# RWKV stage of a hybrid model: a group's head products, normalisation and output move to later turns of the software pipeline

### What does this kernel compute?

```python
x = L0_attn_a_x                                             # 32 sequences of 256 tokens, 128 features, f32
x = x + _L0_attn_a_ref(_layernorm(x, axis=-1), ...)         # the stage that changes
x = x + _L0_ffn_ref(_layernorm(x, axis=-1), ...)            # seven more blocks follow, unchanged
...
def _L0_attn_a_ref(x, mu_x, W_x1, W_x2, x_bias, W_r, W_w1, W_w2, b_w2, W_k, W_v, W_g, u, gn_w, gn_b, W_o):
    shifted = jnp.pad(x, ((0, 0), (1, 0), (0, 0)))[:, :T]
    delta = shifted - x
    low = jnp.tanh((x + delta * mu_x) @ W_x1).reshape(B, T, 5, PROJ_LR)
    mus = jnp.einsum('blnr,dnr->blnd', low, W_x2) + x_bias
    xr, xw, xk, xv, xg = [x + delta * mus[:, :, i] for i in range(5)]
    r = (xr @ W_r).reshape(B, T, N_HEADS, HEAD_QK)
    w = (jnp.tanh(xw @ W_w1) @ W_w2 + b_w2).reshape(B, T, N_HEADS, HEAD_QK)
    k = (xk @ W_k).reshape(B, T, N_HEADS, HEAD_QK)
    v = (xv @ W_v).reshape(B, T, N_HEADS, HEAD_V)
    g = xg @ W_g
    w = -jnp.exp(w)
    def step(S, inp):
        r_t, k_t, v_t, w_t = inp
        o_t = jnp.einsum('bhk,bhkv->bhv', r_t, S) + jnp.einsum('bhk,hk,bhk,bhv->bhv', r_t, u, k_t, v_t)
        S = jnp.exp(w_t)[..., None] * S + k_t[..., :, None] * v_t[..., None, :]
        return (S, o_t)
    ...
    mean = o.mean(-1, keepdims=True)
    var = o.var(-1, keepdims=True)
    o = ((o - mean) * jax.lax.rsqrt(var + EPS)).reshape(B, T, VAL_DIM)
    o = (o * gn_w + gn_b) * (g * jax.nn.sigmoid(g))
    return o @ W_o
```

### What does the change do?

`rS` gets a second buffer and `gg` a third. TensorE does `heads(g-1)` behind the values of g and the mixes of g+1 and `out(g-2)` just ahead of it; `turn_back` moves behind the receptance product. `low1` moves from bank 4 to bank 0. VectorE opens a turn with `gated(g-2)`, does the residual of g-2 among the scans, and the variance and normalisation of g-1 behind them; the loops of VectorE and TensorE get one turn more. ScalarE squares, roots and scales group g-1 in one turn.

```diff
--- before.py
+++ after.py
@@ -305,11 +305,11 @@
         dec = sb("dec", [P, 2, GW])
         kv = sb("kv", [P, VQ, GW])
         S = sb("S", [P, VQ, 2, T + 1])
-        rS = sb("rS", [P, VQ, GW])
+        rS = sb("rS", [P, 2, VQ, GW])
         ruk = sb("ruk", [HK, GW])
         cv = sb("cv", [P, GW])
         th = sb("th", [P, GW])
-        gg = sb("gg", [P, 2, GW])
+        gg = sb("gg", [P, 3, GW])
         sq = sb("sq", [P, GT * HA, VD])
         ss = sb("ss", [P, GT * HA])
         ve = sb("ve", [P, GT * HA])
@@ -333,7 +333,7 @@
         NORM = 5
         ORDER = (1, 3, 2, 4, 0)
         BANK = {"m0": 0, "m1": 1, "m2": 2, "m3": 3, "m4": 0, "w": 0, "vv": 1, "gate": 2, "c": 3, "low0": 3,
-                "turn": 4, "nT": 4, "y": 4, "low1": 4}
+                "turn": 4, "nT": 4, "y": 4, "low1": 0}
         at = {name: bank[:, b, :] for name, b in BANK.items()}
         at["tw"] = at["r"] = vp[:, 0, :]
         at["k"] = vp[:, 1, :]
@@ -418,8 +418,8 @@
 
             def gate(p):
                 dve.wait_ge(s["th_done"], p + 1)
-                at_least(dve, s["z_done"], p - 1)
-                nc.vector.scalar_tensor_tensor(out=gg[:, p % 2, :], in0=th[:], scalar=1.0, in1=at["gate"],
+                at_least(dve, s["z_done"], p - 2)
+                nc.vector.scalar_tensor_tensor(out=gg[:, p % 3, :], in0=th[:], scalar=1.0, in1=at["gate"],
                                                op0=ALU.add, op1=ALU.mult).then_inc(s["gg_done"], 1)
 
             def variance(p):
@@ -448,47 +448,48 @@
                 dve.wait_ge(s["nt_out"], p + 1)
                 dve.wait_ge(s["gg_done"], p + 1)
                 at_least(dve, s["y_done"], p)
-                nc.vector.tensor_tensor(z[:], nt[:], gg[:, p % 2, :], ALU.mult).then_inc(s["z_done"], 1)
+                nc.vector.tensor_tensor(z[:], nt[:], gg[:, p % 3, :], ALU.mult).then_inc(s["z_done"], 1)
 
             def residual(p):
                 dve.wait_ge(s["y_done"], p + 1)
                 xg = k.X[:, p * GT:(p + 1) * GT, :].rearrange("p a b -> p (a b)")
                 nc.vector.tensor_tensor(xg, at["y"], xg, ALU.add).then_inc(s["res_done"], 1)
 
-            for g in range(-3, NG + 1):
+            for g in range(-3, NG + 2):
+                if has(g - 2):
+                    gated(g - 2)
                 if has(g):
                     for v in range(VQ):
                         outer(g, v)
                 if has(g + 1):
                     mix_out(g + 1, 0)
                     mix_out(g + 1, 1)
-                if has(g - 1):
-                    variance(g - 1)
                 if has(g):
+                    scan(g, 0)
                     bonus_key(g)
-                    scan(g, 0)
                 if has(g + 1):
                     mix_out(g + 1, 2)
-                if has(g - 1):
-                    normalise(g - 1)
-                if has(g + 1):
                     mix_out(g + 1, 3)
                     mix_out(g + 1, 4)
                 if has(g):
-                    for v in range(1, VQ):
-                        scan(g, v)
+                    scan(g, 1)
+                if has(g - 2):
+                    residual(g - 2)
+                if has(g):
+                    scan(g, 2)
+                    scan(g, 3)
                 if has(g - 1):
-                    gated(g - 1)
+                    variance(g - 1)
+                if has(g + 2):
+                    mix_in(g + 2)
+                if has(g - 1):
+                    normalise(g - 1)
+                if has(g + 3):
+                    moments(g + 3)
+                if has(g + 1):
+                    gate(g + 1)
                 if has(g):
                     bonus_value(g)
-                if has(g + 2):
-                    mix_in(g + 2)
-                if has(g + 1):
-                    gate(g + 1)
-                if has(g - 1):
-                    residual(g - 1)
-                if has(g + 3):
-                    moments(g + 3)
             dve.wait_ge(s["res_done"], NG)
 
         @block.gpsimd
@@ -518,8 +519,8 @@
                 pool.wait_ge(s["scan_done"], VD * p + 2 * v + 2)
                 if v == 0:
                     pool.wait_ge(s["r_out"], p + 1)
-                    at_least(pool, s["oc_done"], p)
-                nc.gpsimd.tensor_tensor(seq(rS[:, v, :]), S[:, v, :, 0:T], seq(rr[:, p % 2, :]), ALU.mult).then_inc(s["rs_done"], 1)
+                    at_least(pool, s["oc_done"], p - 1)
+                nc.gpsimd.tensor_tensor(seq(rS[:, p % 2, v, :]), S[:, v, :, 0:T], seq(rr[:, p % 2, :]), ALU.mult).then_inc(s["rs_done"], 1)
 
             for g in range(-3, NG + 1):
                 if has(g + 1):
@@ -529,11 +530,13 @@
                     read(g, 0)
                 if has(g + 1):
                     add_x(g + 1, 3)
+                if has(g):
+                    read(g, 1)
+                    read(g, 2)
                 if has(g + 2):
                     difference(g + 2)
                 if has(g):
-                    for v in range(1, VQ):
-                        read(g, v)
+                    read(g, 3)
                 if has(g + 3):
                     inverse(g + 3)
 
@@ -553,7 +556,6 @@
                 i = ORDER[j]
                 if j == 0:
                     pe.wait_ge(s["low_out"], 2 * p + 2)
-                    at_least(pe, s["ew_done"], p)
                 elif j == 1:
                     at_least(pe, s["vv_out"], p)
                 elif j == 2:
@@ -565,7 +567,7 @@
 
             def turn_in(p):
                 pe.wait_ge(s["xn_done"], p + 1)
-                at_least(pe, s["low_out"], 2 * p)
+                at_least(pe, s["res_done"], p - 3)
                 for i in range(GT):
                     mm = nc.tensor.transpose(at["turn"][:, i * P:(i + 1) * P], k.xn[:, p % 2, i, :], k.ident[:])
                 mm.then_inc(s["turned"], 1)
@@ -635,7 +637,7 @@
                 for v in range(VQ):
                     pe.wait_ge(s["rs_done"], VQ * p + v + 1)
                     for i in range(GT):
-                        nc.tensor.matmul(oc[:, i, :], lhsT=rS[:, v, i * P:(i + 1) * P], rhs=w["a_sel"][:, v, :],
+                        nc.tensor.matmul(oc[:, i, :], lhsT=rS[:, p % 2, v, i * P:(i + 1) * P], rhs=w["a_sel"][:, v, :],
                                          start=(v == 0 and i == 0), stop=False, skip_group_check=True)
                 pe.wait_ge(s["cv_done"], p + 1)
                 for i in range(GT):
@@ -647,25 +649,25 @@
                 pe.wait_ge(s["xm_done"], p + 1)
                 at_least(pe, s["cv_done"], p - 1)
                 nc.tensor.matmul(at["low0"], lhsT=w["a_wx1"][:, 0:P], rhs=xm[:], start=True, stop=True).then_inc(s["low_done"], 1)
-                at_least(pe, s["res_done"], p - 2)
-                pe.wait_ge(s["xT_ready"], p + 1)
+                at_least(pe, s["ew_done"], p)
                 nc.tensor.matmul(at["low1"], lhsT=w["a_wx1"][:, 32:32 + P], rhs=xm[:], start=True, stop=True).then_inc(s["low_done"], 1)
 
-            for g in range(-3, NG + 1):
+            for g in range(-3, NG + 2):
                 if has(g):
                     for v in range(VQ):
                         values(g, v)
                 if has(g + 1):
                     for j in range(5):
                         mixes(g + 1, j)
+                if has(g - 2):
+                    out(g - 2)
+                if has(g - 1):
+                    heads(g - 1)
                 if has(g + 2):
                     turn_in(g + 2)
                 if has(g + 1):
                     decay_low(g + 1)
                     plain_value(g + 1)
-                if has(g - 1):
-                    turn_back(g - 1)
-                if has(g + 1):
                     key(g + 1)
                     decay(g + 1)
                     gate(g + 1)
@@ -674,9 +676,7 @@
                 if has(g + 1):
                     receptance(g + 1)
                 if has(g - 1):
-                    out(g - 1)
-                if has(g):
-                    heads(g)
+                    turn_back(g - 1)
                 if has(g + 2):
                     low_rank(g + 2)
 
@@ -758,14 +758,14 @@
 
             for g in range(-3, NG + 1):
                 if has(g - 1):
-                    root(g - 1)
+                    square(g - 1)
                 if has(g + 2):
                     evac(g + 2)
                 if has(g + 1):
                     decay_low(g + 1)
                     plain_value(g + 1)
                 if has(g - 1):
-                    affine(g - 1)
+                    root(g - 1)
                 if has(g + 1):
                     key(g + 1)
                     decay(g + 1)
@@ -773,8 +773,8 @@
                     receptance(g + 1)
                 if has(g + 3):
                     layernorm(g + 3)
-                if has(g):
-                    square(g)
+                if has(g - 1):
+                    affine(g - 1)
                 if has(g + 2):
                     low_rank(g + 2, 0)
```

### What does the profiler show before the change?

The page is one execution under the profiler, slowest core; times in us unless marked ns, Lnnn a source line. Parts: engine busy times, 40 slices in busy tenths (PEclk is TensorE's granted clock), DMA queues, the critical chain, the costliest instruction groups (busy, mean ns, idle before and its releaser), DMA issues. The chain is left out here.

```text
span 3610.3 us, 49465 instructions
## 1 busy us (share of the span) xinstructions
PE 3125.8 (87%) x16500; PEld 2058.4 (57%) x16500; DVE 2380.7 (66%) x5557; ACT 1703.2 (47%) x3659; POOL 1192.1 (33%) x1204
## 2 busy tenths in 40 slices
PE   6999964999872999997579996788979999999989
PEld 3454454888631444444568885687735555555557
DVE  5887775444595777775844444003479999999964
ACT  2434322333232799997133332212446666666644
POOL 3444331000132677775110001101224444444432
PEclk9999966999986999999589996557989999999999
DMA  3000012111032111101221100000000000000001
GB/s 109 1 1 1 1 35 69 36 36 34 16 112 78 29 29 29 30 26 39 60 73 36 45 1 1 0 0 26 1 1 1 1 1 1 1 1 1 1 4 44
DMA packets 106556, 91.24 MB, mean 25 GB/s; under 512 B 15501, under 2 KB 96147, under 8 KB 104000
## 3 DMA queue, kind: packets, MB, share of 16 engines
q1 hardware_dynamic: 104928, 87.25, 7.6%
q10 hardware_dynamic: 1376, 0.82, 0.1%
HBM read 57.60 MB, written 30.15 MB: 24 GB/s over the span
## 5 line engine op out<-in xcount | busy, mean ns | idle before, releaser
L2328 ACT ACTIVATE m_x_hT<-m_x_hid,wm_b 128x260 f32<-128x260 f32 x512 | 242.8, 478 | 436.3 <-PE m_x_hid L2250 436.3
L1326 POOL TENSOR_TENSOR c_tE<-c_tE,c_tDm 128x256 f32<-128x256 f32 x512 | 372.9, 730 | 138.9 <-ACT c_tE L1286 122.3
L1209 DVE TENSOR_REDUCE c_tM<-c_tpa 128x2 f32<-128x512 f32 x512 | 330.1, 682 | 131.1 <-PE c_tpa L1111 130.2
L1286 ACT ACTIVATE c_tE<-c_tpb 128x512 f32<-128x512 f32 x512 | 310.1, 607 | 43.0 <-PE c_tpb L1128 43.0
L2250 PE MATMUL m_x_hid<-m_x_xg,wm_w 128*128 128x260 f32 x1024 | 306.3, 386 | 11.0 <-ACT m_x_hT L2328 7.5
L2258 PE MATMUL m_x_yp<-m_x_hT,wm_w 128*128 128x260 f32 x1024 | 300.8, 383 | 0.0
L1662 POOL TENSOR_TENSOR b_wkv<-b_at,b_rec 128x512 f32<-128x512 f32 x128 | 163.3, 1276 | 306.0 <-DVE b_rec L1598 306.0
L1111 PE MATMUL c_tpa<-c_tK,c_Qm 96*128 96x256 f16 x1024 | 204.9, 283 | 49.8 <-DMA c_Qm<-aug_d 36.7
L79 POOL TENSOR_TENSOR rstd<-vareps,neg_half 128x4 f32<-128x4 f32 x80 | 86.4, 1080 | 460.4 <-DVE vareps L68 460.4
L2175 DVE TENSOR_SCALAR m_x_yT<-m_x_yp,wm_b 128x260 f32<-128x260 f32 x128 | 62.6, 489 | 256.1 <-PE m_x_yp L2258 256.1
L1267 ACT ACTIVATE c_tDm<-wc_pos,c_LD 128x128 f32<-128x128 f32 x512 | 209.2, 411 | 21.0 <-PEq L93 21.0
(11 more groups left out here) (322 smaller groups left out, 7363.0 us busy)
## 6 DMA issues: line engine op xcount, KB each, us to landing
m_x_ir<-idx_d SPq DMA_DIRECT2D x16, 1040.0 KB, 6.8
xn_d<-xn SPq DMA_DIRECT2D x32, 256.0 KB, 2.3
m_x_xs<-xn_d SPq DMA_DIRECT2D x16, 512.0 KB, 4.1
c_tK<-k_d SPq DMA_DIRECT2D x32, 192.0 KB
c_Qm<-q_d SPq DMA_DIRECT2D x128, 48.0 KB
wm_w<-in_m_w SPq DMA_DIRECT2D x2, 2048.0 KB, 9.4
gate_d<-c_pgate SPq DMA_DIRECT2D x16, 256.0 KB
q_d<-c_phi SPq DMA_DIRECT2D x32, 128.0 KB
```

What stands on the lines that cost most here:

```text
L1209: nc.vector.tensor_reduce(out=M[:, u % 2, 2 * h:2 * h + 2], in_=pa[:, h % 2], axis=AX.X, op=ALU.max).then_inc(s["max_done"], 1)
L1286: nc.scalar.activation(E[:, h % 8].rearrange("p a q -> p (a q)"), pb[:, h % 2, :], ACT.Exp).then_inc(s["exp_done"], 1)
L1326: nc.gpsimd.tensor_tensor(diag, diag, Dm[:, u % 2, h:h + 1, :].to_broadcast([P, 2, P]), ALU.mult).then_inc(s["dmul_done"], 1)
L2328: nc.scalar.activation(hT[:, e % 2, j, :], hid[:, c % 2, 0:QW], ACT.Gelu, bias=w["m_b1"][:, c:c + 1]).then_inc(s["gelu_done"], 1)
```

### How long did it take before?

| | before |
|---|---|
| time, median of 3 | 3604.78 us (3604.7 to 3609.48) |
| profiled execution, its own time | 3612.22 us |
| its span | 3610.3 us |
| the stage that changes | about the first 500 us of the span |
| TensorE / VectorE / ScalarE / GpSimd busy in 228 to 284 us | 51.82 / 45.55 / 22.63 / 23.29 us of 56 |
| granted TensorE clock in 228 to 284 us | 0.97 |

### What did the forecast say?

Neither engine fills the 28.12 us period; VectorE's sequence near 24.1 us plus a stop of about 2.5 sets it at 26.6. Saving 1.5 us over about 15 groups, 22 us, gives 3582 us, range 3554 to 3606.

### What happened to the run time?

The kernel needs nearly the same time, 0.38% less.

| | before | after |
|---|---|---|
| time, median of 6 runs | 3605.53 us (3602.51 to 3609.48) | 3591.95 us (3590.33 to 3593.84) |
| ratio to before, 95% interval | | 0.9962 (0.995 to 0.9973) |
| profiled execution, its own time | 3612.22 us | 3593.28 us |
| its span | 3610.3 us | 3591.5 us |
| first outer product to first outer product, two turns that follow each other | 28.12 and 28.66 us | 27.00 and 27.55 us |

The change makes the kernel 13.6 us faster, 0.38%. In the two profiled executions the stage ends 12.6 us earlier; the other 6.3 us between their two spans lie behind the stage, where both kernels run the same program.

The account below looks back on a forecast made before the run.

Parts of the forecast that it names:

- The main cause: RWKV stage, turn's end: taking head products, 3.74 us and the closing products, off the path to VectorE's values removes its 4.0-4.1 us stop.
- The new stop: VectorE ahead of z of group g-2, waiting for the affine pass behind the layernorm on ScalarE: about 2.5 us, period 26.6.
- The way to slower: Chain moments to z, plus a root holding back ScalarE's key and decay: period 29 us, about 3618 us; slower 0.11.
- what VectorE and GpSimd do to each other: Scans beside GpSimd: first ones now meet additions of x, bonus key and later scans may meet less; counted zero.
- 1.5 us over about 15 groups: Whole RWKV stage: the period's gain per group over all groups, 22 us, giving 3582 us.
- VectorE's own sequence: VectorE's turn in the RWKV stage without the stop: stays near 24.1 us (28.1 less 4.0), no work goes away.
- few us: End of the RWKV stage: the longer pipeline adds at most a few us there.

### Why was the prediction right, and where it missed?

**The main cause was forecast and is shown.** The kernel became 13.6 us faster because the head products no longer stand ahead of the values at a turn's end: VectorE's stop in a turn shrank from 4.00 to 2.56 us. The prediction said that the 20 head products stood between the last scan's read and the values that VectorE waits for, and that the gain comes from taking them off that path. In the trace of the kernel before they start (238.88) behind two things at once, the last read (to 238.66) and the output product in front of them (237.99, 1.05 us). With the heads alone put back at the turn's end and everything else left as changed, the kernel took 3662.26 us, 1.0145 of the kernel before, where the change gives 0.9962. That is a difference of 66 us, of which an estimated 30 is a slower TensorE clock: a stretch of its products took 6.18 and 5.26 us in two turns, against 3.39 at the higher clock. The rest is still more than the gain. The other parts of the change do not gain by themselves. Whether the heads moved without those parts would gain was not run.

**The new stop was forecast in place and size.** The prediction put a stop of about 2.5 us where 4.0 had been, made by the chain moments, power, layernorm, affine, z, with TensorE's bonus value, low-rank products and values close behind. The trace has 2.56 us ahead of z. The values would have released the outer product only about 0.2 us earlier: with the affine pass moved ahead of the layernorm the stop moved to TensorE (2.40 us) and the kernel gained nothing clear (ratio 0.9958 against 0.9962); with the bonus value moved ahead of the moments it lost 11 us; with both moves it gained 24, of which some 7 in the first two turns. The way to slower that the prediction named, a period of 29 us by that same chain together with a late root on ScalarE, did not come: the turns take 27.00 and 27.55 us.

**VectorE's work stayed the same, and that the sum is zero was luck.** The prediction counted zero for what VectorE and GpSimd do to each other: the first scans might lose, the bonus key and the later scans might gain. These are VectorE's groups before and then after, from 120 to 400 us (columns: count, busy us, mean ns of one, idle time before them):

```profile
L404 DVE TENSOR_TENSOR_SCAN a_S<-a_dec,a_kv 128x256 f32<-128x256 f32 x77 | 77.4, 1063 | 0.0
...
L410 DVE SCALAR_TENSOR_TENSOR a_ruk<-a_rr,wa_u,a_kk 64x512 f32<-64x512 f32 x10 | 15.7, 1575 | 0.0
L382 DVE SCALAR_TENSOR_TENSOR a_xm<-a_delta,wa_mux,a_xT 128x512 f32<-128x512 f32 x10 | 9.8, 976 | 0.0
...
L432 DVE TENSOR_SCALAR a_ve<-a_ss 128x64 f32<-128x64 f32 x10 | 8.2, 815 | 0.0
```

```profile
L404 DVE TENSOR_TENSOR_SCAN a_S<-a_dec,a_kv 128x256 f32<-128x256 f32 x83 | 92.7, 1164 | 0.0
...
L382 DVE SCALAR_TENSOR_TENSOR a_xm<-a_delta,wa_mux,a_xT 128x512 f32<-128x512 f32 x11 | 17.2, 1562 | 3.2 <-POOL a_delta L511 3.2
...
L410 DVE SCALAR_TENSOR_TENSOR a_ruk<-a_rr,wa_u,a_kk 64x512 f32<-64x512 f32 x10 | 7.2, 717 | 0.0
...
L432 DVE TENSOR_SCALAR a_ve<-a_ss 128x64 f32<-128x64 f32 x11 | 2.0, 181 | 0.0
```

The bonus key (L410) fell from 1575 to 717 ns: it now starts ahead of GpSimd's first read (249.36 and 249.52 us), and that read takes 1.70 us, where before it started with an addition of x under way. The first step of the normalisation (L432) fell from 815 to 181, with GpSimd idle beside it. The first mix (L382) rose from 976 to 1562 ns, since a read of the state starts just ahead of it (232.63 and 232.71 us), and the scans rose from 1063 to 1164. This is read off the timelines; no run isolates it. Eight scans and one each of the others come to +0.81 + 0.59 - 0.86 - 0.63 = -0.1 us a turn. The directions that the prediction named held (the first two scans went from 1.25 to 2.38 us, the other six from 6.72 to 6.35), but the sum also rests on the first mix and the normalisation, which it did not name. The Trainium skill, "SBUF — State Buffer", section "SBUF: two separate sides", has VectorE and GpSimd share a port pair as an exclusive lock, which a VectorE operation with two SBUF inputs takes too where the GpSimd operation reads SBUF. The trace agrees in that the same instruction takes 0.7 or 1.6 us by what runs beside it, and in that the first mix ends 0.55 us after the read beside it in both kernels (read to 233.72, mix to 234.27 after; 238.66 and 239.21 before).

**The step that missed is the sum, "1.5 us over about 15 groups".** A turn gained 1.15 us on the mean of nine, not 1.5. The stop shrank by 1.44 us (from 4.00 to 2.56), but a new one of 0.3 us stands ahead of the first mix, which waits for GpSimd's difference, itself queued behind two reads of the state. The prediction, which left VectorE's own sequence at 24.1 us, did not count it.

The ends of the pipeline gave back more than the "few us" that the prediction named for its end and did not take off the 22 us that it forecast, and at both ends. These are the first turn of the kernel after, with the window at its end, and then the first turn of the kernel before:

```profile
49.70 0.69 DVE L396 TENSOR_TENSOR a_kv<-a_vp,a_kk 128x512 f32<-128x512 f32 x1 [2.80 <-PE a_vp L553]
...
71.93 2.04 PE L651 MATMUL a_bank<-a_xm,wa_wx 128*128 128x512 f32 x2 [5.91 <-DVE a_cv L417]
...
73.77 1.91 PE L653 MATMUL a_bank<-a_xm,wa_wx 128*128 128x512 f32 x2
...
77.37 0.69 DVE L396 TENSOR_TENSOR a_kv<-a_vp,a_kk 128x512 f32<-128x512 f32 x1 [5.59 <-PE a_vp L553]
```

```profile
72.00:80.00 8.00, 8.00 (x13) 3.12 (x14) 2.08 (x3) 2.84 (x6) 0.00 (x0) 0.68 0.01 3
```

```profile
51.19 0.69 DVE L396 TENSOR_TENSOR a_kv<-a_vp,a_kk 128x512 f32<-128x512 f32 x1 [1.19 <-PE a_vp L550]
...
72.43 1.02 PE L649 MATMUL a_bank<-a_xm,wa_wx 128*128 128x512 f32 x2
...
75.21 0.69 DVE L396 TENSOR_TENSOR a_kv<-a_vp,a_kk 128x512 f32<-128x512 f32 x1 [1.98 <-PE a_vp L550]
```

From the first group's outer product to the second's it is 27.67 us now, and was 24.02. In that turn there are no heads yet; TensorE is through its shorter list early and sits idle for 5.91 us until the bonus value arrives, the granted clock is 0.68 in the window that follows, and the low-rank products take 2.04 and 1.91 us, where they took 1.02 each. Counted from the first outer product, the low-rank products start 1.0 us later than before (22.23 and 21.24 us), and from there to the next outer product it takes 5.44 us and not 2.78: most of the loss is the slower clock. With the bonus value moved ahead of the moments this turn took 24.28 us. At the other end, from the last group's first outer product to the last residual is 33.76 us now (455.82 to 489.58), and was 30.88 (471.26 to 502.14): heads, normalisation and output of the last group follow one another with nothing beside them. The accounts of the two traces, by the start of the first outer product of each group: the first group starts 1.5 us earlier, the first turn costs 3.7, the second gains 0.6, the other 13 gain 17.0 (367.49 to 350.53 us; the last two of them 2.3 and 2.0), the end costs 2.9. That is 12.6 us, beside the 13.6 us measured and the 22 us forecast.

### What carries over to other kernels?

Where an engine stops for one wait, look for the next chain that ends at nearly the same moment before pricing the wait's removal: here a stop of 2.56 us was worth 0.17 us a turn by itself, and a second chain, worth less than nothing alone, had to be shortened with it to bring 1.6. Work moved to a later turn of a software pipeline is paid for in the first turn, which lacks it, and behind the last, where it has nothing beside it; price those turns by themselves. And ask of an engine that loses its filler in a turn not only whether it waits, but at what speed it works afterwards.

### What did the runs show of the hardware?

TensorE's clock answered to a hole of 5 to 6 us inside a loop that is otherwise full. With the heads put back at the turn's end, after 5.47 us idle, the granted clock was 0.50 and two products behind the hole took 1.97 and 2.07 us, not 1.07 and 1.12; in the first turn of the changed kernel, after 5.91 us idle, two others took 2.04 and 1.91, not 1.02 each. Shorter holes were followed by a fall in some turns and not in others. In the kernel before, products behind 2.18 us idle took up to 1.91 us for 1.02 (granted clock 0.76 from 228 to 232 us), and behind 1.82 us idle in the next turn the clock stayed at 1.00. With the bonus value moved ahead of the moments, four products of the values behind the same hole of 2.1 us took 1.98 us in one turn and 2.48 in the next. The Trainium skill, "TensorE: Matmul & The Clock Gate", Part 1, says that the array's default is the throttled state and that activity releases it; the trace with the heads put back agrees, with 0.50 right behind the hole (249 to 252 us) and 1.00 again in the window from 255.2 to 260 us.

Turns of even and odd groups differ by 0.55 us in the kernel before and after alike (28.12 and 28.66, 27.00 and 27.55), and VectorE's busy time differs by as much (22.90 and 23.45). In the changed kernel the difference lies in the first four scans of a turn, 2.38 and 2.05 us for two each against 2.73 and 2.23, while GpSimd's additions of x beside them take 2.52 and 1.43 us against 2.88 and 1.62. Why these differ from turn to turn is left open; no run took it apart.
